# Four graph layers on one core: degrees of group 1 by TensorE, a second load queue, idle products on TensorE, the last store by graph, and a new order of fill and drain

## The chip, the cores and the metric

The kernel runs on one core of a Trainium2 chip. Five engines work on queues of their own: TensorE (PE in the profile, with PEld for its weight loads), VectorE (DVE), ScalarE (ACT), GpSimd (POOL) and SyncE (SP), which here only issues transfers. Each queue is strictly in order; the engines meet through semaphores. The metric is the device time in microseconds of one execution; the time before is the median of three runs, 603.62 us.

## What is computed

64 graphs of 128 nodes with 256 features, each with its own 128x128 matrix `adj` (entries not negative, mostly zero), go through four layers. Each has a residual and a layer norm.

```python
x = _layernorm(x + _L0_gnn_ref(x, adj, W0))   # relu([x, (adj @ x) / max(deg, eps)] @ W0.T), deg = adj.sum(-1)
x = _layernorm(x + _L1_gnn_ref(x, adj, ...))  # two hypergraph convolutions 256 -> 512 -> 256, relu and norm between, + x
x = _layernorm(x + _L2_gnn_ref(x, adj, ...))  # (adj @ (x @ W + b)) / deg
x = _layernorm(x + _L3_gnn_ref(x, adj, ...))  # attention with adj > 0.5 as mask, softmax over axis 1, elu
```

## The kernel before

**Tiling.** One graph fills the 128 partitions. Graphs are loaded and stored in groups of four (`GROUP`), 16 groups, with two buffers for each. A product of two features matrices is made of three: both factors are split into a rounded part (`_hi`) and a rest (`_lo`), and `split_product` adds hi*hi, hi*lo and lo*hi in PSUM. ScalarE makes the rounded part (`round_xt`, `round_z`, ...), VectorE or GpSimd the rest.

**Stages.** For each graph PE runs `l0_project` (6 products of 512 columns), `l0_aggregate`, `adjacency`, `conv1_aggregate`, `conv1_product`, `conv2_aggregate`, `conv2_product`, `l2_aggregate`, `l2_product`, `l3_sources`, `l3_aggregate` and `l3_product`. The other engines do norms and splits between them: a norm is `means` (VectorE), `variance` (ScalarE), `power` (GpSimd), and then GpSimd scales the next matrix by it (`scale_l0`, `scale_l1a`, `scale_l1b`).

**Order.** Each engine has one list, written out by hand as calls: `fill()`, 52 equal rounds of `step(s)`, and `drain()`. In a round, the stages work on different graphs. Within `fill()` and `drain()` the order is given line by line, and an engine that reaches a call whose inputs are missing holds up everything behind it on that engine.

**Preparation.** The fill also prepares the weights. ScalarE rounds the two halves of `w0` (`round_w0`), PE sums the columns of `w1` (`w1_column_sums`), VectorE centres it (`centre_w1`), ScalarE scales `w2_g` by gamma (`scale_w2`). VectorE forms `gamma_columns` and `beta_columns` from `w2_rows`; PE spreads them to rows (`w2_constant_rows`), and VectorE uses them in `keep_rows`. `layer_columns` (VectorE), `layer_constant_rows` (PE) and `keep_layer_rows` (VectorE) do the same for the last two layers.

**Degrees.** `an_t` is `adj` transposed, each column divided by its node's degree. For that the inverse degrees, one per partition, have to stand along the free axis of every partition. For group 0, PE transposes them (`first_degree_rows`) and VectorE multiplies (`first_an`). For every later group SP stores them to memory and loads them back to all partitions (`turn_degrees`), and GpSimd multiplies (`scale_adjacency`). `turn_degrees` waits on SP until its store has landed. For group 1 it stands ahead of the loads of group 2.

**Loads.** All transfers are issued by SP in one list: `xt_in` of graph 0, the two halves of `w0`, `identity`, adjacency of group 0, then the rest of group 0 and the other weights. `load_adj(n)` for n of 2 and more waits until group n - 2 has been used, `load_x(n)` until `l0_residual` of its last graph.

```python
sp.wait_ge(deg_stored, n * 16)              # turn_degrees: SP holds here until the store has landed
dve.wait_ge(w2_rows_loaded, 4 * 16)         # gamma_columns, beta_columns: w2, gamma, beta and b2, all four
```

Of the kernel before, what the change touches and what calls it, by code (L numbers as in the profile page):

```python
# [18 lines left out]
GROUP = 4  # L19

def build(nc, x, x_t, adj, adj_t, ident, w0_t, w1_t, b1, gamma_c, gamma, beta, w2_t, b2, w_l2, b_l2,
          w_l2_t, w_l3, w_l3_t, attn, w2, degrees_dram, out):
    G, P, _, F = x.shape
# [5 lines left out]
    with ExitStack() as ctx:  # L29
# [147 lines left out]
        w2_rows_loaded = sem("w2_rows_loaded")  # L177
        wl_loaded = sem("wl_loaded")
# [128 lines left out]
        def stage_from_group1(f, s, lag):  # L307

            if s - lag >= GROUP:
                stage(f, s, lag)  # L310
# [15 lines left out]
        def _(sp):  # L326
# [22 lines left out]
            def turn_degrees(n):  # L349
# [4 lines left out]
                sp.wait_ge(deg_stored, n * 16)  # L354
# [22 lines left out]
            for dst, src in ((w2_rows[:], w2), (gamma_row[:], gamma.partition_broadcast(P)),  # L377
                             (beta_row[:], beta.partition_broadcast(P)),
                             (b2_row[:], b2.partition_broadcast(P))):
                sp.dma_start(dst, src).then_inc(w2_rows_loaded, 16)  # L380
            for dst, src in ((attn_row[:], attn.partition_broadcast(P)), (wl3[:], w_l3), (wl3_t[:], w_l3_t),
# [3 lines left out]
            turn_degrees(1)  # L385
# [6 lines left out]
            for n in range(G - 4, G):  # L392
                store(n)
            for i in range(2):
                sp.wait_ge(stored[i], G // 2 * 16 + 16)
# [3 lines left out]
        def _(pe):  # L399
# [28 lines left out]
            def layer_constant_rows():  # L428

                pe.wait_ge(wl_cols_made, 1)  # L430
                pe.wait_ge(an_ready, GROUP)
# [8 lines left out]
            def first_degree_rows():  # L440


                pe.wait_ge(ident_loaded, 16)
                pe.wait_ge(deg_inverted, GROUP)
                for j in range(GROUP):
                    mm = pe.transpose(bank_l3[:, j * P:(j + 1) * P],
                                      deg_inv[:, 0, j:j + 1].to_broadcast([P, P]), identity[:])
                mm.then_inc(degree_rows_made, 1)

# [114 lines left out]
            def fill():  # L564
                l0_project(0)
                first_degree_rows()
                w1_column_sums()
                adjacency(0)
                l0_aggregate(0)
                adjacency(1)  # L570
                adjacency(2)
                l0_project(1)
                adjacency(3)
                l0_aggregate(1)
# [1625 lines left out]
```

## Time and profile before

| what | us |
|---|---|
| median of three runs | 603.62 (603.27 to 603.69) |
| profiled execution, own time | 602.01 |
| its span, first to last instruction | 600.2 |
| PE busy in the span | 568.6 |
| VectorE busy | 556.2 |
| ScalarE busy | 486.8 |
| GpSimd busy | 465.0 |

The profile is one execution. Idle time of PE tells most where the span is longer than the work: 31.6 us of the span lie outside PE's records, nearly all of them in the first 95 and the last 55 us. Between them PE has no gap. A second view is the granted clock of PE, which is at one of two levels, 1.0 (2.4 GHz) or 0.5 (1.2 GHz).

### The profile page before, as it was taken

The numbers are of one execution on the slowest core, as the hardware profiler recorded it, in microseconds if no ns is written. First come the engines' busy times: TensorE is split into PE (matmuls) and PEld (weight loads), VectorE is DVE, ScalarE is ACT, GpSimd is POOL, SyncE is SP. The second block draws the span as 40 slices with busy tenths as digits, with TensorE's granted clock in tenths as the row PEclk, the third lists the DMA queues.
The fourth block names the chain that finished last, engine by engine and source line by source line (L and its number), as shares of the span: only waits on it lengthen the run. The fifth ranks groups of instructions, "written<-read, shape, count | busy, mean of one in ns | idle before, by whom it ended". The sixth has DMA issues, their size and how long they took to land.

```text
span 600.2 us, 16523 instructions
## 1 busy us (share of the span) xinstructions
PE 568.6 (95%) x3924; PEld 519.1 (86%) x3924; DVE 556.2 (93%) x2320; ACT 486.8 (81%) x1563; POOL 465.0 (77%) x832
## 2 busy tenths in 40 slices
PE   4779999999999999999999999999999999999973
PEld 3568898999999999999999999999999999998962
DVE  4799989999999999999999999999999999999993
ACT  3366778888888888888888888888888888888784
POOL 3358866888888888888888888988888888888641
PEclk9799999999999999999999999999999999999995
DMA  8723031220312223120312312031221313000000
GB/s 280 247 65 98 2 89 37 73 89 7 120 37 79 83 72 89 49 81 33 122 39 73 89 72 89 3 123 37 73 88 71 90 31 95 37 3 36 2 35 36
DMA packets 18670, 43.10 MB, mean 72 GB/s; under 512 B 4112, under 2 KB 4752, under 8 KB 18576
## 3 DMA queue, kind: packets, MB, share of 16 engines
q1 hardware_dynamic: 18576, 42.05, 21.4%
q8 instruction: 34, 0.56, 0.4%
q14 instruction: 60, 0.49, 0.3%
HBM read 33.62 MB, written 8.42 MB: 70 GB/s over the span
## 4 chain that ended last, share of the span: by engine, by line
PE 83%; issue 4%; POOL 3%; SPq 3%; DMA 2%; DVE 2%; ACT 2%; POOLq 0%; DVEq 0%; ACTq 0%
PE bank_sh L485 9%; PE bank_conv L462 9%; PE bank_l L462 9%; PE bank_l L463 9%; PE bank_l L465 9%; PE bank_conv L463 9%; PE bank_conv L465 9%; PE bank_agg L485 8%; PE bank_l L485 5%; PE bank_l L480 4%; PE bank_adj L455 2%; DMA degrees_dram<-deg_inv 2%; PE bank_adj L536 1%; DMA at_in<-in_adj_cols 1%; POOL rstd_l L1913 1%
## 5 line engine op out<-in xcount | busy, mean ns | idle before, releaser
L1913 POOL TENSOR_TENSOR rstd_l<-var_eps_l,minus_half 128x1 f32<-128x1 f32 x192 | 114.0, 594 | 41.2 <-ACT squares_l L841 40.8
L841 ACT ACTIVATE squares_l<-y,shift_l 128x256 f32<-128x256 f32 x128 | 64.6, 505 | 18.1 <-DVE shift_l L1136 17.7
L462 PE MATMUL bank_l<-wl_hi,ax_hi 128*128 128x256 f32 x256 | 71.1, 301 | 1.5 <-DVE ax_lo L1419 0.9
L485 PEld LDWEIGHTS bank_sh<-s_l1a,h 128*128 128x128 f32 x512 | 66.5, 191 | 6.4 <-POOL s_l1a L1918 3.4
L485 PE MATMUL bank_sh<-s_l1a,h 128*128 128x128 f32 x512 | 67.9, 276 | 2.8 <-POOL s_l1a L1918 2.8
L1913 POOL TENSOR_TENSOR rstd_l1a<-var_eps_l1a,minus_half 128x1 f32<-128x1 f32 x64 | 39.6, 619 | 34.4 <-ACT squares_l1a L841 32.9
L463 PE MATMUL bank_l<-wl_lo,ax_hi 128*128 128x256 f32 x256 | 65.6, 280 | 0.0
L462 PE MATMUL bank_conv<-w_hi,sh_hi 128*128 128x256 f32 x256 | 63.3, 283 | 0.0
L463 PE MATMUL bank_conv<-w_lo,sh_hi 128*128 128x256 f32 x256 | 61.7, 277 | 0.0
L462 PE MATMUL bank_l<-w_hi,xt_hi 128*128 128x512 f32 x128 | 52.0, 406 | 8.5 <-DVE w_lo L1148 7.2
L793 ACT ACTIVATE sh_hi<-bank_sh 128x512 fp32r<-128x512 f32 x64 | 38.2, 597 | 25.2 <-PE bank_sh L485 24.9
L841 ACT ACTIVATE squares_l1a<-h,shift_l1a 128x512 f32<-128x512 f32 x64 | 46.3, 723 | 15.2 <-DVE shift_l1a L1136 15.0
L1961 POOL TENSOR_SCALAR s_rhs<-h_t,edge_inv 128x128 f32<-128x128 f32 x64 | 39.9, 625 | 22.7 <-DVE edge_inv L1293 22.7
L1918 POOL TENSOR_SCALAR s_l<-adj_sb,rstd_l 128x128 f32<-128x128 f32 x64 | 52.0, 812 | 5.4
L462 PE MATMUL bank_conv<-w_hi,z_hi 128*128 128x512 f32 x128 | 56.1, 439 | 0.0
L1443 DVE CUSTOM_DVE_ANT_0 junk<-y,wa_row 128x256 f32<-128x256 f32 x128 | 54.1, 422 | 0.0
L463 PE MATMUL bank_l<-w_lo,xt_hi 128*128 128x512 f32 x128 | 51.7, 404 | 0.0
L463 PE MATMUL bank_conv<-w_lo,z_hi 128*128 128x512 f32 x128 | 51.2, 400 | 0.0
L462 PEld LDWEIGHTS bank_conv<-w_hi,sh_hi 128*128 128x128 f32 x256 | 48.1, 188 | 3.3 <-DVE sh_lo L1366 0.9
L462 PEld LDWEIGHTS bank_l<-wl_hi,ax_hi 128*128 128x128 f32 x256 | 48.5, 189 | 2.7 <-DVE ax_lo L1412 1.2
L465 PE MATMUL bank_l<-wl_hi,ax_lo 128*128 128x256 f32 x256 | 50.8, 280 | 0.0
L463 PEld LDWEIGHTS bank_conv<-w_lo,sh_hi 128*128 128x128 f32 x256 | 48.1, 188 | 2.6
(140 smaller groups left out, 2113.2 us busy)
## 6 DMA issues: line engine op xcount, KB each, us to landing
out_x<-out_st SPq DMA_DIRECT2D x16, 512.0 KB, 4.9
xt_in<-in_x_feats SPq DMA_DIRECT2D x15, 512.0 KB, 3.8
x_in<-in_x_nodes SPq DMA_DIRECT2D x15, 512.0 KB, 4.7
a_in<-in_adj_rows SPq DMA_DIRECT2D x16, 256.0 KB, 2.7
at_in<-in_adj_cols SPq DMA_DIRECT2D x16, 256.0 KB, 3.2
deg_row<-degrees_dram SPq DMA_DIRECT2D x15, 256.0 KB, 4.0
w_raw<-in_w_t SPq DMA_DIRECT2D x2, 256.0 KB, 3.4
w<-in_w_t SPq DMA_DIRECT2D x1, 512.0 KB, 6.3
```

Source lines behind the costliest of these rows:

```text
L455: pe.matmul(bank_adj[:, 0:P + 2], h_t[:, i, j], s_rhs[:, i, j], start=True, stop=True).then_inc(adj_done, 1)
L462: pe.matmul(psum, hi[c], w_hi[:, c], start=(c == 0), stop=False)
L463: pe.matmul(psum, hi[c], w_lo[:, c], start=False, stop=False)
L465: mm = pe.matmul(psum, lo[c], w_hi[:, c], start=False, stop=(c == n - 1))
L480: pe.matmul(bank_l0[:, 0:F], an_t[:, g // GROUP % 2, g % GROUP], pb_sb[:, g % 2], start=False, stop=True, skip_group_check=True).then_inc( ...
L485: mm = pe.matmul(chunk(psum, c), chunk(stationary, c), moving, start=True, stop=True)
L793: act.activation(sh_hi[:, g % 2], bank_sh[:], ACT.Copy).then_inc(sh_rounded, 1)
L841: act.activation(squares[n][:, r], Y[n][:, r], ACT.Square, scale=WIDTH[n] ** -0.5, bias=shift[n][:, r:r + 1], accum_out=var_eps[n][:, r:r ...
L1443: dve.tensor_tensor_reduce(junk[:, r, a], y2[:, r], wa_row[:, a], 1.0, 0.0, ALU.mult, ALU.add, wh_y2[:, r, a:a + 1]).then_inc(ready, 1)
L1913: pool.tensor_tensor(rstd[n][:, r:r + 1], var_eps[n][:, r:r + 1], minus_half[:], ALU.pow).then_inc(rstd_ready[n], 1)
L1918: pool.tensor_scalar(dst, matrix, rstd[n][:, g % 2:g % 2 + 1], None, ALU.mult)\
L1961: pool.tensor_scalar(s_rhs[:, i, j, 0:P], h_t[:, i, j], edge_inv[:, i, j:j + 1], None, ALU.mult).then_inc(s_rhs_ready, 1)
```

## The change

- **Degrees of group 1** are turned by PE too: `first_degree_rows(1)` into `bank_l2`, and `first_an(1)` on VectorE for all four graphs. SP's `turn_degrees(1)` and GpSimd's `scale_adjacency(4)` to `(7)` are gone. The counts that later groups wait for are lowered by one.
- **`w0`**: its second half and `identity` are issued by ScalarE at the head of its list and no longer by SP.
- **`beta` and `b2`** get semaphores of their own. `gamma_columns` waits for two transfers, `beta_columns` for three, `keep_rows` for `b2`.
- **Idle products**: `keep_warm(n)` issues n products of 128 columns of ones into `bank_l2`, 11 ahead of `l0_project(0)` and 7 behind it. Nothing reads them.
- **The last group** is stored by graph, four transfers of 128 KB, each as soon as its graph is done.
- **The lists** of `fill()` and `drain()` of all four engines are written in another order. `step(s)` is the same.

```diff
-                sp.wait_ge(deg_stored, n * 16)
+                sp.wait_ge(deg_stored, (n - 1) * 16)
...
-            for c in range(KT):
-                sp.dma_start(w0_raw[:, c], w0_t[:, c]).then_inc(w0_loaded[c], 16)
-            sp.dma_start(identity[:], ident).then_inc(ident_loaded, 16)
+            sp.dma_start(w0_raw[:, 0], w0_t[:, 0]).then_inc(w0_loaded[0], 16)
...
             load_x(1)
-            turn_degrees(1)
             for n in range(2, G):
...
-            for n in range(G - 4, G):
+            for n in range(G - 4, G - 1):
                 store(n)
+            for j in range(GROUP):
+                sp.wait_ge(out_ready, GRAPHS - GROUP + j + 1)
+                sp.dma_start(out[G - 1][:, j], out_st[:, 1, j]).then_inc(stored[1], 16)
...
-            def first_degree_rows():
+            def first_degree_rows(n):
                 pe.wait_ge(ident_loaded, 16)
-                pe.wait_ge(deg_inverted, GROUP)
+                pe.wait_ge(deg_inverted, GROUP * (n + 1))
+                psum = (bank_l3, bank_l2)[n]
...
+            def keep_warm(n):
+                pe.wait_ge(consts_set, CONSTS)
+                for _ in range(n):
+                    pe.matmul(bank_l2[:, 0:P], ones_col[:].to_broadcast([P, P]),
+                              ones_col[:].to_broadcast([P, P]), start=True, stop=True)
...
             def fill():
+                keep_warm(11)
                 l0_project(0)
-                first_degree_rows()
+                keep_warm(7)
+                first_degree_rows(0)
                 w1_column_sums()
...
+            act.dma_start(w0_raw[:, 1], w0_t[:, 1]).then_inc(w0_loaded[1], 16)
+            act.dma_start(identity[:], ident).then_inc(ident_loaded, 16)
             fill()
...
             def gamma_columns():
-                dve.wait_ge(w2_rows_loaded, 4 * 16)
+                dve.wait_ge(w2_rows_loaded, 2 * 16)
...
             def beta_columns():
-                dve.wait_ge(w2_rows_loaded, 4 * 16)
+                dve.wait_ge(w2_rows_loaded, 2 * 16)
+                dve.wait_ge(beta_loaded, 16)
...
             def scale_adjacency(g):
-                pool.wait_ge(deg_row_loaded[i], (g // (2 * GROUP) + i) * 16)
+                pool.wait_ge(deg_row_loaded[i], g // (2 * GROUP) * 16)
```

Line numbers in the lists below are those of each kernel's own file, so equal work has another line before and after. The first place is SP's list behind the first loads. `xt_in` and `x_in` there are `load_x(1)`, `degrees_dram` and `deg_row` are `turn_degrees`, `a_in` and `at_in` are `load_adj`. Before:

```order
L346 DMA xt_in<-in_x_feats 128x1024
L347 DMA x_in<-in_x_nodes 128x1024
L353 DMA degrees_dram<-deg_inv 128x4 [waits deg_inverted]
L355 DMA deg_row<-degrees_dram 128x512 [waits deg_stored]
L337 DMA a_in<-in_adj_rows 128x512 [waits w_col_ready,h_ready,penalty_ready,an_ready,deg_sum]
L338 DMA at_in<-in_adj_cols 128x512
L346 DMA xt_in<-in_x_feats 128x1024 [waits y_l0_ready,xt_split]
```

The same place after the change:

```order
L348 DMA xt_in<-in_x_feats 128x1024
L349 DMA x_in<-in_x_nodes 128x1024
L339 DMA a_in<-in_adj_rows 128x512 [waits w_col_ready,h_ready,penalty_ready,an_ready,deg_sum]
L340 DMA at_in<-in_adj_cols 128x512
L348 DMA xt_in<-in_x_feats 128x1024 [waits y_l0_ready,xt_split]
L349 DMA x_in<-in_x_nodes 128x1024
L355 DMA degrees_dram<-deg_inv 128x4 [waits deg_inverted]
L357 DMA deg_row<-degrees_dram 128x512 [waits deg_stored]
```

The loads of group 2 (`a_in`, `at_in`) have moved ahead of the first store of degrees, which is now that of group 2.

The second place is PE's list around `l0_project(2)` (the run of products `w_hi,xt_hi` to `w_hi,xt_lo` into `bank_l`). `bank_adj` is `adjacency`, `pb_sb,an_t` is `l0_aggregate`, `bank_agg` is `conv1_aggregate`, `identity,w_cols` is `w2_constant_rows`. Before:

```order
L455 MATMUL bank_adj<-s_rhs,h_t 128x130
L480 MATMUL bank_l<-pb_sb,an_t 128x256
L485 MATMUL bank_agg<-s_l,y 128x128 x2
L462 MATMUL bank_l<-w_hi,xt_hi 128x512
L463 MATMUL bank_l<-w_lo,xt_hi 128x512
L462 MATMUL bank_l<-w_hi,xt_hi 128x512
L463 MATMUL bank_l<-w_lo,xt_hi 128x512
L465 MATMUL bank_l<-w_hi,xt_lo 128x512 x2
L462 MATMUL bank_conv<-w_hi,z_hi 128x512
```

After:

```order
L464 MATMUL bank_adj<-s_rhs,h_t 128x130
L489 MATMUL bank_l<-pb_sb,an_t 128x256
L464 MATMUL bank_adj<-s_rhs,h_t 128x130
L494 MATMUL bank_agg<-s_l,y 128x128 x2
L424 MATMUL bank_sh<-identity,w_cols 128x128 x2
L426 MATMUL bank_conv<-identity,w_cols 128x128 x2
L471 MATMUL bank_l<-w_hi,xt_hi 128x512
L472 MATMUL bank_l<-w_lo,xt_hi 128x512
L471 MATMUL bank_l<-w_hi,xt_hi 128x512
L472 MATMUL bank_l<-w_lo,xt_hi 128x512
L474 MATMUL bank_l<-w_hi,xt_lo 128x512 x2
```

`w2_constant_rows` has moved from behind `conv1_product(0)` to ahead of `l0_project(2)`.

The third place is VectorE's list around `conv1_bias(0)` (the row that writes `u`). `wa_cols` and `wl_sums` are `layer_columns`, `b_row<-b_row` to `w_g` is `keep_rows`, `shift_l1a` is `means(0, "l1a")`. Before:

```order
L1176 ISA junk,wa_cols<-wl,attn_row 128x256
L1176 ISA wa_cols 128x1
L1194 TENSOR_REDUCE wl_sums<-wl_t 128x2
L1195 TENSOR_REDUCE wl_sums<-wl_t 128x2
L1358 SCALAR_TENSOR_TENSOR u<-bank_conv,dn,b_row 128x512
L1206 TENSOR_SCALAR b_row<-b_row 128x256
L1207 TENSOR_SCALAR w_beta_row<-bank_conv 128x256
L1154 SCALAR_TENSOR_TENSOR w_g<-bank_sh,w_g 128x256 x4
L1136 TENSOR_SCALAR shift_l1a<-y_sum_l1a 128x1
```

After:

```order
L1375 SCALAR_TENSOR_TENSOR u<-bank_conv,dn,b_row 128x512
L1190 ISA junk,wa_cols<-wl,attn_row 128x256
L1190 ISA wa_cols 128x1
L1190 ISA junk,wa_cols<-wl,attn_row 128x256
L1190 ISA wa_cols 128x1
L1190 ISA junk,wa_cols<-wl,attn_row 128x256
L1190 ISA wa_cols 128x1
L1190 ISA junk,wa_cols<-wl,attn_row 128x256
L1190 ISA wa_cols 128x1
L1209 TENSOR_REDUCE wl_sums<-wl_t 128x2
L1210 TENSOR_REDUCE wl_sums<-wl_t 128x2
L1150 TENSOR_SCALAR shift_l1a<-y_sum_l1a 128x1
```

`keep_rows` has moved ahead of `conv1_bias(0)`, and `layer_columns` from ahead of it to behind it.

## Rows read from the trace of the kernel before

**Rows 1.** The page's head.

```profile
span 600.2 us, 16523 instructions
```

**Rows 2.** Busy time by stretch: stretch, length, engines (records), granted clock, DMA share, GB/s.

```profile
30.00:40.00 10.00, 6.72 (x42) 5.33 (x41) 9.19 (x26) 6.64 (x20) 5.71 (x10) 1.00 0.16 58
40.00:50.00 10.00, 9.07 (x60) 7.74 (x59) 10.00 (x36) 5.54 (x16) 5.66 (x9) 1.00 0.41 110
50.00:60.00 10.00, 10.00 (x63) 8.61 (x64) 8.92 (x40) 7.80 (x27) 9.90 (x17) 1.00 0.25 76
60.00:70.00 10.00, 9.00 (x65) 8.22 (x64) 9.08 (x33) 6.36 (x21) 9.33 (x17) 1.00 0.01 2
70.00:80.00 10.00, 10.00 (x70) 9.20 (x70) 9.17 (x38) 9.58 (x30) 7.07 (x15) 1.00 0.31 105
80.00:90.00 10.00, 10.00 (x70) 9.22 (x69) 8.95 (x33) 6.64 (x21) 5.95 (x13) 1.00 0.16 30
100.00:200.00 100.00, 100.00 (x713) 92.70 (x712) 96.97 (x413) 86.41 (x282) 84.94 (x153) 1.00 0.20 67
```

**Rows 3.** The chain that ended last, two pieces: start, length, what.

```profile
16.52 10.79 DMA degrees_dram<-deg_inv
...
28.22 4.15 DMA at_in<-in_adj_cols
```

**Rows 4.** Timeline of PE: start, length, instruction, records; idle before and releaser.

```profile
22.76 0.77 PE L462 MATMUL bank_l<-w_hi,xt_hi 128*128 128x512 f32 x1 [0.65 <-DVE y L1338]
...
27.17 1.03 PE L465 MATMUL bank_conv<-w_hi,z_lo 128*128 128x512 f32 x2
...
36.26 1.16 PE L485 MATMUL bank_sh<-s_l1a,h 128*128 128x128 f32 x8 [2.78 <-POOL s_l1a L1918]
```

**Rows 5.** Timeline of ScalarE in the fill.

```profile
16.69 1.70 ACT L782 ACTIVATE w_g<-w_g,gamma_col 128x256 f32<-128x256 f32 x4 [1.53 <-DMA w_g<-in_w_t]
...
32.47 0.21 ACT L743 ACTIVATE s_rhs<-at_in 128x4 f32<-128x4 f32 x1
...
33.53 0.71 ACT L841 ACTIVATE squares_l1a<-h,shift_l1a 128x512 f32<-128x512 f32 x1
```

**Rows 6.** Timeline of VectorE in the fill.

```profile
20.96 0.69 DVE L1176 CUSTOM_DVE_ANT_0 out_st<-w_rows,gamma_row 128x512 f32<-128x512 f32 x1 [2.85 <-DMA b_row<-in_b]
...
24.79 0.43 DVE L1176 CUSTOM_DVE_ANT_0 junk<-wl,attn_row 128x256 f32<-128x256 f32 x1
...
28.24 0.75 DVE L1358 SCALAR_TENSOR_TENSOR u<-bank_conv,dn,b_row 128x512 f32<-128x512 f32 x1 [0.69 <-PE bank_conv L465]
...
31.27 0.15 DVE L1136 TENSOR_SCALAR shift_l1a<-y_sum_l1a 128x1 f32<-128x1 f32 x1
```

**Rows 7.** PE and transfers in short stretches: busy, granted clock, DMA share, GB/s.

```profile
4.00:6.00 2.00, 0.00 (x0) 1.00 0.77 214
...
10.00:11.00 1.00, 1.00 (x6) 1.00 1.01 400
...
24.00:26.00 2.00, 2.00 (x6) 0.50 0.35 135
```

**Rows 8.** SP's store and load of the degrees of group 2; GpSimd later.

```profile
43.48 0.43 SPq L353 DMA_DIRECT2D degrees_dram<-deg_inv  x1
...
47.87 0.33 SPq L355 DMA_DIRECT2D deg_row<-degrees_dram  x1
...
52.65 1.08 POOL L1913 TENSOR_TENSOR rstd_l<-var_eps_l,minus_half 128x1 f32<-128x1 f32 x2
```

**Rows 9.** Issue to landing, 2 KB stores of degrees (median) and 512 KB stores.

```profile
degrees_dram<-deg_inv SPq DMA_DIRECT2D x15, 2.0 KB, 1.6
...
DMA to landing us min/median/max: 2.6/4.9/5.6
```

**Rows 10.** Timeline of ScalarE near the end.

```profile
587.89 0.60 ACT L857 ACTIVATE out_st<-y,shift_std,rstd_l 128x256 f32<-128x256 f32 x1
588.40 0.39 ACT L815 ACTIVATE p_att<-em_att,nm_att 128x128 f32<-128x128 f32 x1
```

More of the change, by code:

```diff
@@ L972, in fill @@
+                variance(4, "l1b")
+                leaky(2)
+                variance(7, "l0")
+                round_z(6)
+                round_sh(5)
                 variance(1, "l3")
-                variance(5, "l1a")
                 exp_att(2)
-                variance(4, "l1b")
+                round_xt(10)
+                keep_pb(8)
                 shift_l3(1)
-                variance(7, "l0")
                 norm_l3(1)
-                round_xt(10)
-                round_z(6)
                 round_ax3(2)
-                keep_pb(8)
@@ L1016, in drain @@
                 shift_l3(55)
-                variance(61, "l0")
-                norm_l3(54)
+                leaky(57)
+                variance(60, "l1a")
+                exp_att(57)
+                variance(56, "l3")
+                round_z(61)
                 norm_l3(55)
-                relu_u(60)
-                leaky(57)
+                keep_pb(62)
+                shift_l3(56)
+                norm_l3(56)
+                scale_x3(58)
                 variance(59, "l1b")
-                exp_att(57)
@@ L1037, in drain @@
+                round_sh(60)
+                variance(61, "l1a")
+                exp_elu(57)
+                variance(62, "l0")
+                round_ax(59)
+                keep_pb(63)
+                variance(57, "l3")
+                shift_l3(57)
+                variance(60, "l1b")
                 round_z(62)
-                variance(61, "l1a")
-                shift_l3(56)
-                keep_pb(63)
-                norm_l3(56)
+                norm_l3(57)
                 round_ax3(58)
-                variance(60, "l1b")
+                round_sh(61)
@@ L1078, in drain @@
-                norm_l3(58)
-                variance(63, "l1b")
                 shift_l3(59)
                 exp_elu(60)
+                leaky(61)
                 norm_l3(59)
+                exp_att(61)
+                variance(60, "l3")
+                variance(63, "l1b")
+                shift_l3(60)
+                norm_l3(60)
                 round_ax3(61)
@@ L1600, in fill @@
                 node_rowsum(5)
+                node_clamp(7)
+                degrees(8)
+                l0_residual(3)
+                degree_clamp(8)
+                split_sh(1)
+                degree_inverse(8)
+                conv1_bias(2)
+                incidence(8)
+                beta_bias(2)
                 means(3, "l0")
-                split_z(2)
+                means(2, "l1a")
+                base_sum(2)
+                raw_degree_inverse(8)
                 split_wl()
-                node_clamp(7)
```

822 lines of the change are left out of this document (400 added, 422 removed).

## The prediction

> **What bounds the kernel now.** I read the busy time by stretch first. In the rounds PE is busy without a gap, 100.00 of 100 us at the full clock, and VectorE 96.97 [rows 2]. `step(s)` is not changed, so what the change can win lies in the fill and the drain. In the fill PE is busy 6.72 us between 30 and 40, 9.07 between 40 and 50 and 9.00 between 60 and 70 [rows 2]; from there on it runs nearly solid. So the end of the fill comes earlier by as much as PE's last long stall ends earlier, unless new stalls follow.
>
> Next I read what released PE, in its timeline. `l0_project(2)` and `conv1_product(0)`, twelve products of 512 columns, run from 22.76 to about 28.0 (the last two start at 27.17, 0.43 us apart); at 24 to 26 the granted clock is 0.50, the 1.2 GHz level [rows 4, 7]. The longest stall, 2.78 us, ends at 36.26 with `conv2_aggregate(0)` [rows 4]. I take that row as the mark for the fill.
>
> The chain of waits names what stands behind the marks. SP held from 16.52 for 10.79 us for the 2 KB store of the degrees of group 1, which lay behind all the other loads, and only then loaded the adjacency of group 2, 4.15 us more [rows 3]. ScalarE met that load at 32.47 and so ran `variance(0, "l1a")` only at 33.53, although its mean was out at 31.27 [rows 5, 6]. VectorE stood 2.85 us before 20.96 for `b2`, which `gamma_columns` doesn't read [rows 6].
>
> **The front, to 21 us.** Eleven idle products end before `l0_project(0)`, so they delay nothing; they may bring it to the full clock, and the second half of `w0` is issued 0.9 us sooner (two issues of SP, 0.45 us each, in front of it). I count neither: ScalarE's `scale_w2` waits for `w_g` until 16.69 [rows 5], and what PE does earlier ends in front of that wait. `keep_rows` and the copies behind it cover the gain; if `w_g` came at once, about 1 us of it would show. `w_g` itself comes earlier by 0 to 0.94, since SP issues two transfers less ahead of it. At 4 to 6 us the transfers moved 214 GB/s, at 10 to 11 400 [rows 7], so issuing is what limits at first, and I take 0.7.
>
> The Trainium skill, "DMA: Bandwidth & Descriptors", section "Issuing engines are not separate DMA queues", says that transfers issued from several engines share the same 16 DMA engines and that only the issuing time is saved, usually little. By it this term is at most the issuing time and rather small, and the sum would be some 0.3 us less; the rows with 214 and 400 GB/s speak for the larger value here.
>
> From here on, times in the new order are a replay: each engine's new list, with the durations of the old timeline and the waits that the lists contain. `scale_w2` ends at 15.99 + 1.70 = 17.69. Behind it on ScalarE now stand `round_xt(3)`, `keep_pb(1)` and `variance(0, "l0")`, 1.3 us together, then a power and a scaling on GpSimd, 1.2: `conv1_aggregate(0)` at 20.2. VectorE's extra `first_an(1)`, 0.69 us, falls into the 2.85 us in which it waited before [rows 6]. That wait is gone: `beta_columns` and `gamma_columns`, four reductions of 0.62, end at about 20.3 where the second pair ended near 23.9. `first_degree_rows(1)`, four transposes, falls into idle time of PE.
>
> **To the mark.** PE runs `w2_constant_rows` at 20.7. Its products may be at the low clock, as these same twelve were before; PE again has several gaps between 15 and 20. At that clock: 0.9 for four transposes and 5.25 for the twelve products [rows 4], end at 26.85; at the full clock half of it, end at 23.8. I take the low clock, as the nearest row is this same place, and keep both ends. VectorE then needs 0.67 for `conv1_bias(0)` and 2.75 for `layer_columns` (24.79 to 27.54, when it went idle 0.69 before 28.24 [rows 6]), which has moved between it and the mean: 30.35. From variance to the mark it was 2.73 (33.53 to 36.26 [rows 4, 5]) with a power of 1.08; the usual one is 0.57, so 2.2. The mark is at **32.65** instead of 36.26, 3.6 earlier. At the full clock it is at 29.8, 6.4 earlier. Of this, `adjacency(7)`, 0.23, is moved behind the mark: **3.4**, or 6.2.
>
> Neither the degrees' round trip nor the loads of group 2 are in this path any more: the loads are issued at about 15.5, behind 1 MB of `load_x(1)`, and land before 28, and `edge_weights(8)`, which waits for them, stands behind `keep_adj(7)` now. GpSimd loses four multiplications of 0.55, in a stretch where it is not the bound.
>
> **Behind the mark.** PE's work is the same, with 1.9 us of idle time in it from 40 to 90 [rows 2]. VectorE is the closer limit: at the mean it is ahead by only 31.27 - 30.35 = 0.9. It has been idle 0.8 us between 30 and 50 and 3.9 between 50 and 90 [rows 2], so it can make up 4.7 at most, and it needs 2.5 of these to follow PE. I let it: 3.4 stays. Between 0.9 + 0.8 = 1.7 and 3.4 + 1.9 = 5.3 all is possible at the low clock.
>
> **The drain.** Most of it is a reordering of equal work with PE and VectorE nearly full, and I count the reordering at zero within 0.7 either way (`l3_product(60)`, six products of 256 columns, now stands ahead of `conv2_product(63)`, which the last graph needs; before, it filled a gap behind it). What is sure is at the end. `exp_att(63)` at 588.40 stood behind `norm_l3(61)` [rows 10], which is now ahead of `leaky(63)`: 0.4. The last store shrinks from 512 to 128 KB. The fastest 512 KB store landed in 2.6, and 2 KB take 1.6 [rows 9]: 0 to 1.0, and I take 0.6. Sum for the drain **0.9** (0 to 1.7).
>
> The same page, section "Anatomy of one DMA", gives a fixed cost of about 2.0 us for a transfer (stated for the path through GpSimd). By that the store would save an estimated 0.45 and the sum 0.15 less; the row of 1.6 here is below it.
>
> **The sum.** 3.4 + 0.9 = 4.3. The profiled execution took 602.01 (its span 600.2 [rows 1] and 1.8 around it), which gives 597.7 for its like. The median of the runs is 1.6 above it; against the median I expect 603.62 - 4.3 = **599.3**.
>
> **The rivals.**
> - *The clock stays up* through `l0_project(2)`: for it speaks that the idle products and fewer gaps keep PE busier early on; against it that the gaps between 15 and 20 are still there. The fill wins 6.2, in all 7.1: 596.5. Chance 0.2.
> - *VectorE takes the bound.* It is at 10.00 of 10 between 40 and 50 [rows 2], and is only 0.9 ahead. If it makes up just the 0.8 of idle time, the fill wins 1.7, in all 2.6: 601.0. Chance 0.2.
> - *Slower: GpSimd meets the degrees of group 2 too early.* `scale_adjacency(8)` has moved from behind `scale_edges(10)` to right behind `power(0, "l2")`, which ran at 52.65 [rows 8] and would come at about 50. `degree_inverse(8)` comes later than before, at about 42; with 1 MB of `load_x(2)` ahead of its store the round trip took 4.4 (43.48 to 47.87 [rows 8]); the load back I take at the 4.15 of an adjacency load [rows 3], so the row lands at about 51. A stall of about 1 us is hidden in the gap of PE at 63, and is in the range. But GpSimd's whole queue stands behind it, the scores, splits and edges. Should the store meet a full queue, as that of group 1 did, and take 10.8 [rows 3], the row lands at 57 and GpSimd stands 7 us, of which the fill's 3.4 pay only half: 603.62 + 7.3 - 4.3 - 1.0 = 605.6. From a stall of 5.3 on the change is slower. Chance 0.08.
> - *Nothing of it arrives*: the drain's reordering costs 0.7 and `w_g` doesn't come earlier, and VectorE limits: gain 0.5 to 1, within what can't be told from no change. Chance 0.07.
>
> **How the numbers follow.** The forecast has 0.45, its own range 598.0 to 600.8. No more than 2 in 10 lie outside 596.2 to 602.4: most of the slower rival, part of the fourth, and a little below. 0.2% of this time is 1.2 us, about what a measurement can tell from no change. Faster by more: the forecast, the clock, and most of the second rival, 0.83. Same 0.09, slower 0.08.
>
> **What would show it.** `conv2_aggregate(0)` near 32.6 (29.8 if the clock held), the granted clock of the stretch 21 to 27, ScalarE free of the wait at 32.47, VectorE's `gamma_columns` ending near 20.3, no wait of GpSimd for `deg_row` over 1 us, the rounds at the same pace, and the last store landing about 2 us after its issue. The prediction is wrong if PE reaches the rounds less than 2 us or more than 6 us earlier, or if the drain, from the end of the rounds on, is longer than before.

## The result, and the profile after

The changed kernel takes 601.58 us (median of 10 runs), the kernel before 603.97 in the same runs: a ratio of 0.9964 (0.9949 to 0.9978), 2.2 us less by the ratio, 2.4 by the medians. Forecast were 599.3 us, 4.3 less: about half of that gain is missing, and the measured time lies above the forecast's own range of 598.0 to 600.8.

The profiled execution took 600.75 us, with a span of 599.0, against 602.01 and 600.2 before. The page's head and the busy time by stretch, answering to [rows 1, 2] (stretch, length; PE, PEld, VectorE, ScalarE, GpSimd busy with records; granted clock, DMA share, GB/s):

```profile
span 599.0 us, 16601 instructions
```

```profile
30.00:40.00 10.00, 8.44 (x51) 6.77 (x50) 8.96 (x31) 4.90 (x15) 5.29 (x7) 1.00 0.00 1
40.00:50.00 10.00, 9.60 (x57) 7.98 (x56) 9.69 (x36) 6.37 (x20) 7.96 (x13) 1.00 0.62 183
60.00:70.00 10.00, 9.45 (x69) 8.66 (x68) 8.53 (x34) 8.09 (x28) 7.89 (x14) 1.00 0.01 2
...
570.00:580.00 10.00, 7.95 (x60) 6.97 (x59) 9.49 (x43) 8.06 (x26) 6.20 (x13) 1.00 0.13 53
580.00:590.00 10.00, 7.17 (x32) 6.36 (x31) 5.63 (x25) 5.45 (x16) 2.69 (x6) 0.67 0.09 28
```

The fill is fuller, as meant: PE 8.44 instead of 6.72 between 30 and 40. But at 570 to 580, where PE was 9.56 busy before, it is 7.95. Of this, part is only that the kernel is ahead there (`fill_only`, with the old drain, has 8.57); what the drain costs is read from the table below. PE's timeline, answering to [rows 4]:

```profile
22.31 0.47 PE L471 MATMUL bank_l<-w_hi,xt_hi 128*128 128x512 f32 x1
...
24.72 0.63 PE L474 MATMUL bank_conv<-w_hi,z_lo 128*128 128x512 f32 x2
...
32.44 1.16 PE L494 MATMUL bank_sh<-s_l1a,h 128*128 128x128 f32 x8 [1.03 <-POOL s_l1a L1936]
```

The mark, `conv2_aggregate(0)`, is at 32.44 (36.26 before), almost where it was forecast (32.65). The clock, though, is up: `l0_project(2)` starts with 0.47 us for a product, not 0.77. SP, ScalarE and VectorE, answering to [rows 3, 8], [rows 5] and [rows 6]:

```profile
14.14 0.70 SPq L339 DMA_DIRECT2D a_in<-in_adj_rows  x1
...
41.21 0.33 SPq L355 DMA_DIRECT2D degrees_dram<-deg_inv  x1
45.12 0.33 SPq L357 DMA_DIRECT2D deg_row<-degrees_dram  x1
```

```profile
15.52 1.71 ACT L794 ACTIVATE w_g<-w_g,gamma_col 128x256 f32<-128x256 f32 x4
...
28.96 0.72 ACT L853 ACTIVATE squares_l1a<-h,shift_l1a 128x512 f32<-128x512 f32 x1 [0.67 <-DVE shift_l1a L1150]
...
36.68 0.21 ACT L755 ACTIVATE s_rhs<-at_in 128x4 f32<-128x4 f32 x1
```

```profile
19.11 0.71 DVE L1190 CUSTOM_DVE_ANT_0 out_st<-w_rows,beta_row 128x512 f32<-128x512 f32 x1
...
25.39 0.75 DVE L1375 SCALAR_TENSOR_TENSOR u<-bank_conv,dn,b_row 128x512 f32<-128x512 f32 x1 [0.44 <-PE bank_conv L474]
...
28.79 0.14 DVE L1150 TENSOR_SCALAR shift_l1a<-y_sum_l1a 128x1 f32<-128x1 f32 x1
```

The loads of group 2 go out at 14.14 instead of 27.84, and `edge_weights(8)` at 36.68 holds nobody. `scale_w2` runs at 15.52 without a wait, and VectorE begins its columns at 19.11 without one for `b2`. The degrees of group 2 make their round trip in 3.9 us (41.21 to 45.12).

**Where the lead goes.** The next table tells how much earlier than in the first trace of the kernel before a step starts (us, minus is later): the mark from PE's timeline, the other steps from VectorE's. The names are those of the experiments below; "end" is the difference of the spans.

| kernel | mark | conv1_bias(10) | conv1_bias(59) | l1_residual(63) | l2_residual(63) | end |
|---|---|---|---|---|---|---|
| changed | 3.8 | 3.8 | 2.85 | 0.7 | -0.2 | 1.2 |
| changed, again | 3.8 | 3.7 | 3.0 | 0.9 | 0.7 | 2.1 |
| before, again | 0.3 | -1.1 | -1.7 | -1.8 | -1.9 | -1.9 |
| fill_only | 2.2 | 2.7 | 1.8 | 1.65 | 1.6 | 1.5 |
| drain_only | 0.1 | -2.4 | -2.4 | -4.5 | -4.75 | -3.4 |
| no_warm | 2.3 | 2.25 | 1.5 | -0.6 | -1.5 | -0.1 |
| parts_only | 2.45 | 2.8 | 1.9 | 1.95 | 1.95 | 1.8 |
| best2 | 2.4 | 2.4 | 1.4 | 1.3 | 1.3 | 2.2 |
| best4 | 4.9 | 4.5 | 3.6 | 3.5 | 3.5 | 4.5 |

Three things stand in it. Every kernel with the new drain lists loses 2.1 us between `conv1_bias(59)` and `l1_residual(63)`; those with the old lists lose 0.2 at most. Behind `l2_residual(63)` the new end wins 1.4 (from -0.2 to 1.2, from 0.7 to 2.1). And between `conv1_bias(10)` and `conv1_bias(59)`, that is in the rounds, every lead in the table shrinks by 0.7 to 1.05 (in the traces not shown by 0.4 to 1.35), though `step(s)` is the same; the kernel before, run again, falls back by 0.6 there and `drain_only` by nothing.

The leads hang on which trace of the kernel before they are taken against. Against its second trace, which ended 1.9 us later, the changed kernel's two traces end 3.1 and 4.0 us earlier instead of 1.2 and 2.1; the 2.4 of the medians lies between. The loss in the drain is much the same against both, 2.1 and 2.0.

### The profile page after: what moved, and what is told of

Its sections match the earlier page's. It is cut to its first block, busy times and chain, and to the rows that moved or that the text cites. A ratio compares the mean times of both kernels' runs of the same rounds, so it can differ in the third digit from the quotient of the medians.

```text
span 599.0 us, 16601 instructions
## 1 busy us (share of the span) xinstructions
PE 575.1 (96%) x3964; PEld 524.0 (87%) x3964; DVE 557.5 (93%) x2321; ACT 489.2 (82%) x1563; POOL 469.7 (78%) x828
## 4 chain that ended last, share of the span: by engine, by line
PE 77%; POOL 8%; issue 7%; DVE 5%; ACT 2%; DMA 1%; DVEq 0%; POOLq 0%; SPq 0%; ACTq 0%
PE bank_l L471 8%; PE bank_l L472 8%; PE bank_l L474 8%; PE bank_conv L471 8%; PE bank_conv L472 8%; PE bank_conv L474 8%; PE bank_sh L494 8%; PE bank_agg L494 8%; PE bank_l L494 4%; PE bank_l L489 4%; PE bank_adj L464 2%; POOL rstd_l L1931 2%; PE bank_adj L545 1%; POOL rstd_l1a L1931 1%; POOL an_l1b L1936 1%
## 5 line engine op out<-in xcount | busy, mean ns | idle before, releaser
L1931 POOL TENSOR_TENSOR rstd_l<-var_eps_l,minus_half 128x1 f32<-128x1 f32 x192 | 116.0, 604 | 34.8 <-ACT squares_l L853 33.9
L1931 POOL TENSOR_TENSOR rstd_l1a<-var_eps_l1a,minus_half 128x1 f32<-128x1 f32 x64 | 41.9, 655 | 32.7 <-ACT squares_l1a L853 29.8
L1936 POOL TENSOR_SCALAR s_l<-adj_sb,rstd_l 128x128 f32<-128x128 f32 x64 | 55.3, 864 | 5.7
L1986 POOL TENSOR_TENSOR xt_lo<-xt_in,xt_hi 128x256 fp32r<-128x256 f32 x64 | 47.9, 749 | 9.7 <-ACT xt_hi L770 9.7
L1375 DVE SCALAR_TENSOR_TENSOR u<-bank_conv,dn,b_row 128x512 f32<-128x512 f32 x64 | 47.3, 739 | 4.2 <-PE bank_conv L474 2.4
```

What stands on the lines that cost most here:

```text
L1375: dve.scalar_tensor_tensor(out=u[:, r], in0=bank_conv1[:], scalar=dn[:, s:s + 1], in1=b1_row[:], op0=ALU.mult, op1=ALU.add)\
L1931: pool.tensor_tensor(rstd[n][:, r:r + 1], var_eps[n][:, r:r + 1], minus_half[:], ALU.pow).then_inc(rstd_ready[n], 1)
L1936: pool.tensor_scalar(dst, matrix, rstd[n][:, g % 2:g % 2 + 1], None, ALU.mult)\
L1986: pool.tensor_tensor(xt_lo[:, r], xt_in[:, g // GROUP % 2, g % GROUP], xt_hi[:, r].bitcast(F32), ALU.subtract).then_inc(xt_split, 1)
```

## The experiments

Ratios are to the kernel before: 6 to 12 runs of each kernel beside 16 to 27 of the kernel before on the same chip. Two kernels are told apart only where their intervals don't overlap.

| kernel | ratio | 95% interval |
|---|---|---|
| changed, again | 0.9962 | 0.9947 to 0.9977 |
| fill_only | 0.9952 | 0.9934 to 0.9970 |
| drain_only | 1.0016 | 1.0004 to 1.0027 |
| no_warm | 0.9983 | 0.9972 to 0.9993 |
| one_store | 0.9977 | 0.9964 to 0.9990 |
| parts_only | 0.9954 | 0.9940 to 0.9969 |
| degrees_only | 0.9965 | 0.9953 to 0.9978 |
| queue_only | 0.9971 | 0.9956 to 0.9985 |
| warm_before | 1.0005 | 0.9993 to 1.0017 |
| sp_loads | 0.9961 | 0.9946 to 0.9976 |
| split_later | 0.9972 | 0.9957 to 0.9987 |
| tail60_back | 0.9985 | 0.9972 to 0.9997 |
| tail57_back | 1.0045 | 1.0030 to 1.0061 |
| best2 | 0.9927 | 0.9912 to 0.9942 |
| best3 | 0.9939 | 0.9921 to 0.9957 |
| best4 | 0.9922 | 0.9906 to 0.9939 |
| best5 | 0.9914 | 0.9891 to 0.9937 |

### Fill against drain

The changed kernel again, unaltered:

> The changed kernel once more, for a second trace beside the first. Theory (the new drain gives back what the new fill wins): 2 to 3 us under the kernel before; conv2_product and the residuals of graphs 10 to 55 are 3 to 4 us earlier than before in this trace too, and l2_residual(63) is less than 1 us earlier. Rival (the one trace was a chance run, with a low clock at 580 to 584 that is not the rule): the lead at l2_residual(63) is over 2 us and the span about 597.5.

`fill_only` has the new fill and the old `drain()` on all four engines; `drain_only` is the kernel before with the new `drain()` and the new stores:

```diff
 # fill_only, against the changed kernel; drain_only does the reverse to the kernel before
-            for n in range(G - 4, G - 1):
+            for n in range(G - 4, G):
                 store(n)
-            for j in range(GROUP):
-                sp.wait_ge(out_ready, GRAPHS - GROUP + j + 1)
-                sp.dma_start(out[G - 1][:, j], out_st[:, 1, j]).then_inc(stored[1], 16)
...
 # and the calls in drain() of TensorE, ScalarE, VectorE and GpSimd in the order of the kernel before
```

> The new fill, loads, degrees of group 1 and idle products, with the drain lists and the single last store of the kernel before. Theory (the new order of the drain loses 1.7 us and a low clock in it 1.3 more, the late gains there are 1.2): the fill's lead of about 2.9 to 3.8 us arrives, 2.9 to 3.8 under the kernel before, and so at or under the changed kernel. Rival (the lead melts in the rounds or is smaller in most runs, the drain costs nothing): 0.5 to 1.5 us under the kernel before, and over the changed kernel by the late gains of about 1.

> The kernel before with the new drain lists and the last group stored by graph. Theory: slower than the kernel before by 0.5 to 2 us, with l2_aggregate(63) 1 to 2 us later than before. Rival (the new drain is neutral, only the late gains remain): 0.9 to 1.2 us faster.

The new fill alone gives 0.48%, as much as the whole change (0.36 and 0.38%) within the intervals; the new drain alone costs 0.16%, with its late gains in it. The second trace of the changed kernel agrees with the first: the loss in the drain isn't chance. PE's stalls between 545 and 580 add up to 3.26 us in the new drain (0.48 in the kernel before). The four largest, with idle time and releaser in brackets:

```profile
548.16 0.50 PE L471 MATMUL bank_conv<-w_hi,z_hi 128*128 128x512 f32 x1 [0.65 <-DVE z_lo L1365]
...
564.96 1.16 PE L494 MATMUL bank_sh<-s_l1a,h 128*128 128x128 f32 x8 [0.62 <-POOL s_l1a L1936]
...
578.63 0.71 PE L494 MATMUL bank_l<-att_t,y 128*128 128x128 f32 x4 [1.07 <-DVE att_t L1488]
579.80 1.07 PE L494 MATMUL bank_agg<-an_l1b,y 128*128 128x128 f32 x4 [0.46 <-POOL an_l1b L1936]
```

The last two lie behind `l1_residual(63)`, which starts at 577.10, and so have no part in the 2.1 us lost ahead of it. What fills those 2.1 us is seen in the busy time (PE, PEld, VectorE, ScalarE, GpSimd) from the start of `conv1_bias(59)` to that of `l1_residual(63)`, before and after:

```profile
537.80:577.83 40.03, 39.47 (x280) 35.45 (x279) 38.21 (x157) 33.63 (x106) 28.02 (x50) 1.00 0.04 15
```

```profile
534.95:577.10 42.15, 40.35 (x287) 36.07 (x286) 40.24 (x162) 35.32 (x111) 28.25 (x51) 1.00 0.04 14
```

VectorE is busy 2.0 us longer and idle as long as before (1.8 and 1.9 us). PE is busy 0.9 longer, as `l3_product(60)` now stands there (with it moved back, in `tail60_back`, it is 39.47 again), and idle 1.2 longer. Of VectorE's calls, the new list has `elu_sum(60)`, `l3_residual(60)` and `means(60)` ahead of `l1_residual(63)`, where the old one had them behind it, and `att_inv(61)` the other way round: 1.2 us together. In the rest of the 2.0 the same calls take longer.

Which moved step does it? In the new lists the last steps of older graphs (`l3_product`, `elu_sum`, `l3_residual`, norm) stand further ahead, in front of the chain of graph 63. Two kernels put them back for one graph:

```diff
 # tail60_back (PE; the same for exp_elu, elu_sum, l3_residual, means, power and norm of graph 60)
-                l3_product(60)
                 l3_sources(61)
                 conv2_product(63)
                 l2_product(62)
+                l3_product(60)
```

> The changed kernel with the last steps of graph 60 (l3_product, exp_elu, elu_sum, l3_residual, means, power and norm) back behind the steps of graphs 62 and 63 that they stood behind before. Theory (old graphs' last steps, moved ahead of graph 63's chain, are what the drain loses): l2_aggregate(63) and the end 0.7 to 1.2 us earlier than in the changed kernel. Rival (the drain loses before that, through z_lo(61) and s_l1a(62), and this place has slack): the same time within 0.3 us.

```diff
 # tail57_back (PE; the same for the other engines' last steps of graph 57)
-                l3_product(57)
                 l0_project(63)
...
                 l0_aggregate(63)
+                l3_product(57)
```

> The changed kernel with the last steps of graph 57 (l3_product on TensorE, exp_elu, variance, shift and norm on ScalarE, elu_sum, l3_residual and means on VectorE, power on GpSimd) moved behind l0_aggregate(63) and l0_residual(63). Theory (the drain loses its first 1.0 us at l0_residual(63), since older graphs' last steps stand ahead of it): l0_residual(63) 0.7 to 1 us earlier against the lead of the rounds, and 0.4 to 1 us under the changed kernel. Rival (what is moved away is late elsewhere, as with graph 60): l0_residual(63) earlier, but the end the same or later.

Neither theory holds. With graph 60's steps moved, VectorE's busy time up to `l1_residual(63)` falls by 0.9 us, but its idle time rises by 0.5; the step loses 1.65 instead of 2.1, and the time is no better (0.9985). With graph 57's steps moved it is far worse: `conv1_bias(63)` loses 4.8 us against `conv1_bias(59)`, and the time is 0.45% over the kernel before. So it is shown that the new drain lists as a whole cost 2.1 us up to `l1_residual(63)`: `fill_only` and `best2` below don't lose them, `drain_only` does. That they go into VectorE's longer work ahead of that step is read from the traces. Which calls would have to move to get them back stays open; moving one graph's alone did not do it.

### The late gains

```diff
 # one_store: the changed kernel with the last group in one transfer
-            for n in range(G - 4, G - 1):
+            for n in range(G - 4, G):
                 store(n)
-            for j in range(GROUP):
...
```

> The changed kernel with its last group stored in one transfer of 512 KB, as before. Theory (the last store lands 0.75 us sooner by being 128 KB): 0.6 to 0.9 us over the changed kernel. Rival (the fixed part of a store is most of it): within 0.3 us of the changed kernel.

Against the changed kernel (0.9962 and 0.9964) this is 0.14% or 0.8 us more, the size that the theory says, but the intervals overlap. The traces show it more surely: from the start of the last norm to the end of the span it is 2.9 us (596.09 to 599.0), before 3.7 (596.53 to 600.2). The stores of the changed kernel in its last 25 us (issue to landing, us), answering to [rows 9], and `exp_att(63)`, answering to [rows 10]: it starts 0.37 us after ScalarE's work before it, for its own input, and not behind a norm:

```profile
out_x<-out_st SPq DMA_DIRECT2D x1, 512.0 KB, 2.6
out_x<-out_st SPq DMA_DIRECT2D x4, 128.0 KB, 1.8
```

```profile
587.89 0.40 ACT L827 ACTIVATE p_att<-em_att,nm_att 128x128 f32<-128x128 f32 x1 [0.37 <-DVE nm_att L1476]
```

### The parts of the fill

`parts_only` is the kernel before in its own order of fill and drain, with the degrees of group 1 by TensorE, the second queue and the split waits. `degrees_only` has the first of these, `queue_only` the other two. `sp_loads` is the changed kernel without the second queue.

```diff
 # degrees_only, against the kernel before
-            turn_degrees(1)
...
                 l0_project(1)
+                first_degree_rows(1)
...
                 count_edges(4)
+                first_an(1)
...
-                scale_adjacency(4)    # and 5 to 7
```

> The kernel before in its own order of fill and drain, with three parts of the change: degrees of group 1 by TensorE, the second load queue, the split waits for beta and b2. No idle products, one last store. Theory (these parts take the wait of ScalarE at edge_weights(8) away, the reordering and the clock do the rest): variance(0, l1a) follows its mean at once, conv2_aggregate(0) at about 34, 2 us earlier than before, and the time 1 to 2 us under the kernel before. Rival 1 (the order is all): mark at 36 and no gain. Rival 2 (the parts are all, the new order of the fill adds nothing): 2.5 us or more under the kernel before.

> The kernel before, in its own order, with the degrees of group 1 by TensorE and nothing else of the change: loads all from SP, waits for w2, gamma, beta and b2 not split. Theory (SP's long wait and the late load of group 2 were the stall): ScalarE no longer waits at edge_weights(8), conv2_aggregate(0) at 34 or earlier and 1.5 to 2.8 us under the kernel before, most of what the three parts together won. Rival (b2, the last of the four transfers, holds VectorE and so the mark): mark over 35.5 and under 1 us.

> The kernel before, in its own order, with the second load queue and the split waits for beta and b2 alone. Theory: gamma_columns no longer waits 2.85 us for b2, but SP still holds the loads of group 2 for the degrees: mark within 0.5 us of 36.3, time within 0.6 us of the kernel before. Rival: b2 and the issue order are what held the fill, 1 us or more under the kernel before.

```diff
 # sp_loads, against the changed kernel
-            sp.dma_start(w0_raw[:, 0], w0_t[:, 0]).then_inc(w0_loaded[0], 16)
+            for c in range(KT):
+                sp.dma_start(w0_raw[:, c], w0_t[:, c]).then_inc(w0_loaded[c], 16)
+            sp.dma_start(identity[:], ident).then_inc(ident_loaded, 16)
...
-            act.dma_start(w0_raw[:, 1], w0_t[:, 1]).then_inc(w0_loaded[1], 16)
-            act.dma_start(identity[:], ident).then_inc(ident_loaded, 16)
```

> The changed kernel with the second half of w0 and identity issued by SP again. Theory (the two queues share one bandwidth: with ScalarE's queue xt_in of graph 0 landed in 3.8 us instead of 2.4 and l0_project(0) began at 7.7 instead of 7.2): l0_project(0) begins at 7.2 or earlier, and the mark stays within 0.5 us of 32.4, since behind it VectorE's list sets the pace: the same time within 0.7 us. Rival (the second queue frees SP by 0.9 us and all later loads come so much earlier, which the mark follows): mark 0.7 to 1 us later and the time 0.5 to 1 us more.

The parts alone give 0.46%, as much as `fill_only`'s 0.48%: the second rival is nearer than the theory, and the new order of the fill adds nothing that these runs can tell. The degrees alone give 0.35%. `queue_only` gave 0.29%, against the theory: SP still waits for the degrees, and both ScalarE and GpSimd meet that wait,

```profile
30.58 0.21 ACT L743 ACTIVATE s_rhs<-at_in 128x4 f32<-128x4 f32 x1 [0.84 <-DMA at_in<-in_adj_cols]
```

```profile
29.25 0.71 POOL L1959 TENSOR_TENSOR an_t<-at_in,deg_row 128x128 f32<-128x128 f32 x1 [2.85 <-DMA deg_row<-degrees_dram]
```

but SP reaches its store 0.5 us sooner, the trip is 9.4 us (16.02 to 25.45) instead of 10.8 (10.5 to 11.2 in the four traces with SP's old list), and the mark is at 34.36. In the changed kernel, which no longer has that trip, the second queue is worth nothing that shows: `sp_loads` has its mark at 32.39 and the ratio 0.9961. It even starts sooner, `l0_project(0)` at 7.29 instead of 7.69, since with two queues at once the first 128 KB of `xt_in` land in 3.8 us, before in 2.4. The trace so agrees with the Trainium skill, "DMA: Bandwidth & Descriptors", "Issuing engines are not separate DMA queues": transfers issued by several engines interleave on the same 16 DMA engines.

### What sets the mark

In the traces of both kernels the first `power(0, "l1a")` on GpSimd is slow, and it ends 0.41 to 0.43 us after VectorE's `split_w2` (the row that writes `w_lo` from `w_g`), though before VectorE began first and after GpSimd. Before, VectorE and GpSimd:

```profile
33.66 1.42 DVE L1169 SCALAR_TENSOR_TENSOR w_lo<-w_g,w_hi 128x1024 fp32r<-128x1024 f32 x1 [0.43 <-ACT w_hi L788]
```

```profile
34.41 1.08 POOL L1913 TENSOR_TENSOR rstd_l1a<-var_eps_l1a,minus_half 128x1 f32<-128x1 f32 x1 [0.41 <-ACT squares_l1a L841]
```

After, with a later power of the same kind:

```profile
30.03 1.22 DVE L1183 SCALAR_TENSOR_TENSOR w_lo<-w_g,w_hi 128x1024 fp32r<-128x1024 f32 x1
```

```profile
29.85 1.83 POOL L1931 TENSOR_TENSOR rstd_l1a<-var_eps_l1a,minus_half 128x1 f32<-128x1 f32 x1 [1.60 <-ACT squares_l1a L853]
...
37.25 0.57 POOL L1931 TENSOR_TENSOR rstd_l1a<-var_eps_l1a,minus_half 128x1 f32<-128x1 f32 x1
```

Before, `split_w2` ends at 35.08 and the power at 35.49; after, 31.25 and 31.68. `split_later` moves that one step:

```diff
-                split_w2()
                 l0_residual(2)
                 conv1_bias(1)
+                split_w2()
```

> The changed kernel with split_w2 on VectorE moved from ahead of l0_residual(2) to behind conv1_bias(1). Theory (the first power(0, l1a) on GpSimd cannot read while VectorE runs split_w2, 1.22 us on two operands in SBUF, and ends 0.42 after it, whatever the order): that power takes 0.6 instead of 1.83 us, conv2_aggregate(0) comes at about 31.2 instead of 32.45, 1.2 us earlier, and the time falls by 0.5 to 1.2 us against the changed kernel. Rival (the power is slow for another reason, its first use or the records of GpSimd): still 1.8 us, mark at 32.4, same time.

Its GpSimd, VectorE and PE:

```profile
30.30 0.69 POOL L1931 TENSOR_TENSOR rstd_l1a<-var_eps_l1a,minus_half 128x1 f32<-128x1 f32 x1 [1.60 <-ACT squares_l1a L853]
```

```profile
32.57 1.22 DVE L1183 SCALAR_TENSOR_TENSOR w_lo<-w_g,w_hi 128x1024 fp32r<-128x1024 f32 x1
```

```profile
35.41 0.39 PE L471 MATMUL bank_conv<-w_hi,sh_hi 128*128 128x256 f32 x1 [0.88 <-DVE sh_lo L1383]
```

The power takes 0.69 instead of 1.83 us, so it is shown that GpSimd stands while VectorE runs that step. The mark, at 31.75, follows the power's start by 1.45 us instead of 2.59. The time does not follow (0.9972): PE now waits 0.88 us for `sh_lo`, presumably as VectorE's work is the same and only its order differs. The Trainium skill, "SBUF — State Buffer", "SBUF: two separate sides", gives the rule: VectorE and GpSimd share a pair of ports, and between a VectorE instruction with two inputs in SBUF and a GpSimd instruction that reads SBUF, the one that starts first has the pair for its whole length and the other fully blocks. The traces agree that one blocks the other. On who goes first the changed kernel's trace differs: by the records GpSimd began 0.18 us before VectorE (29.85 and 30.03) and was held all the same.

### Idle products and the clock

```diff
 # no_warm, against the changed kernel; warm_before adds both calls to the kernel before
-                keep_warm(11)
                 l0_project(0)
-                keep_warm(7)
```

> The changed kernel without its 18 idle products. Theory (they keep the clock up through l0_project(2) and conv1_product(0)): the granted clock is 0.50 for some 7 us between 18 and 30, conv2_aggregate(0) comes 2 to 3 us later than in the changed kernel, and the time rises by 1 to 3 us. Rival (the shorter gaps of the new order keep it up alone): clock at 1.00, same mark and same time within 0.5 us.

> The kernel before with the idle products alone, 11 ahead of and 7 behind l0_project(0). Theory (they keep the clock up in the fill also with the old gaps, but SP and ScalarE hold the mark): clock at 1.00 from 20 to 28 in the trace, l0_project(2) and conv1_product(0) 2.6 us shorter, but conv2_aggregate(0) within 0.5 us of 36.3 since variance(0, l1a) still waits for edge_weights(8): time within 0.6 us of the kernel before. Rival (the clock alone is worth the 1.3 us that no_warm lost): 1 to 1.5 us under the kernel before.

> The kernel before once more, for a second trace. If the low clock of the fill changes from execution to execution, it lasts another time than the 6.8 us of the first trace, at another place; if it belongs to the order, 21.2 to 28.0 again. Either way split_w2 ends 1.18 us ahead of conv2_aggregate(0).

The granted clock (third column from the right) at 21 to 24 us, of the changed kernel, `no_warm` and the kernel before again; the last row is the latter's 36 to 40:

```profile
21.00:24.00 3.00, 2.19 (x11) 1.83 (x12) 3.00 (x17) 1.00 (x4) 1.05 (x2) 1.00 1.00 385
```

```profile
21.00:24.00 3.00, 2.18 (x10) 1.79 (x9) 3.00 (x16) 0.99 (x3) 0.74 (x2) 0.66 1.01 391
```

```profile
21.00:24.00 3.00, 2.65 (x8) 2.35 (x9) 2.60 (x15) 0.87 (x3) 0.73 (x2) 0.50 0.94 361
36.00:40.00 4.00, 4.00 (x15) 3.41 (x16) 3.31 (x15) 2.00 (x7) 1.14 (x3) 0.58 0.02 4
```

Without the idle products the time is 0.2% more, as expected, though the intervals just overlap. The clock was low for 3.4 us, where some 7 were expected, and the mark came 1.6 us later, at 34.0, where 2 to 3 were. In the old order they do nothing (1.0005), and against the theory the clock is low there at 20 to 27 and again at 36 to 40. Nor are they sure in the new: of the twelve traces with them there, `fill_only`, `best2`, `best3` and `tail57_back` ran at 0.50 from about 8 to 11, and `one_store` and `best5` from about 22 to 26, where `no_warm` did; the mark of `one_store` is at 33.88. So one trace doesn't show that the idle products keep the clock up. The kernel before, run again, was low for 6.8 and 3.4 us in its fill, in its first trace for 6.8 alone; that execution took 604.15 against 602.01. So the low clock varies with the execution as well as with the order, and the trace from which I worked was of one of the faster executions.

### Versions that beat both

`best2` joins the new fill and stores with the old drain lists and moves `norm_l3(61)` behind `exp_att(63)`. `best3` also moves `variance(61)` and `shift_l3(61)` behind `exp_att(63)`, and VectorE's `l3_residual(61)` and `means(61)` behind `src_weight(63)`. `best4` is `best2` with the move of `split_later`, `best5` is `best4` without the second queue.

```diff
 # best2, ScalarE's drain(), against the kernel before
-                norm_l3(61)
                 exp_att(63)
+                norm_l3(61)
```

> The changed kernel with the drain lists of the kernel before, the last group still stored by graph, and norm_l3(61) moved behind exp_att(63) on ScalarE. Theory (the new drain order loses 2.1 us, the late part wins 1.4): 1.5 to 2.2 us under the changed kernel, and so 4 to 4.5 under the kernel before, with the span about 596.5 where the clock of the fill holds. Rival (the late gain comes only together with the new drain order, because graph 63 has less work beside it there): the same as fill_only, 2.5 to 3 under the kernel before.

> The earlier combination (new fill, drain lists of before, last group stored by graph) with two more steps out of the way of graph 63: l3_residual(61) and means(61, l3) on VectorE behind dst_weight(63), and variance(61, l3), shift_l3(61), norm_l3(61) on ScalarE behind exp_att(63). Theory (between l2_residual(63) and exp_att(63), 4.44 us in that combination and 3.9 in the changed kernel, these are what stands in the way): 0.4 to 0.6 us under the combination, 4.8 to 5.2 under the kernel before. Rival (the time there is the chain of graph 63 itself, on GpSimd): within 0.2 us of the combination.

> The combination of the new fill, the drain lists of before, the last group stored by graph and norm_l3(61) behind exp_att(63), with split_w2 moved in the same way. Theory: 0.5 to 1.2 us under that combination, about 5 to 5.5 under the kernel before. Rival (VectorE takes the bound behind the mark and the lead melts): within 0.3 us of the combination, 4 to 4.5 under the kernel before.

> The second combination (with split_w2 moved) with the second half of w0 and identity issued by SP again. Theory: the same time as that combination within 0.7 us, 4 to 5.4 under the kernel before. Rival: 0.5 to 1 us more.

All four are 0.6 to 0.9% under the kernel before, twice the change's gain, and can't be told from one another. `best2`'s theory holds: it is 2.2 us under the changed kernel, with intervals apart, and without the drain's loss the late gain adds to the fill's. `best3`'s and `best4`'s further steps bring nothing that shows. `best4` in its best trace has a span of 595.7.

## Why the prediction missed by half

- **The fill, 3.4: the size came out, the working did not, and that is luck.** The lead at `conv1_bias(10)` is 3.8 and 3.7. Three errors cancel in the mark. The four reductions were not done at 20.3: the first began at 19.11, they ended at 21.7, and `w2_constant_rows` began 1.1 us late. The clock was forecast low and stayed up, so `conv1_product(0)` ended at 25.35 all the same, instead of 26.85. Against that the first power took 1.83 us where I put 0.57: `split_w2`, which the new order sets beside it, was not in my sum. Nor do the runs show that the new order was needed: `parts_only`, in the old one, wins as much.
- **The idle products, at nothing**: `no_warm` puts them at 0.2%, at the edge of what these intervals can tell.
- **`w_g` earlier by 0.7**: `scale_w2` does begin 0.7 sooner than in `sp_loads` (15.52 and 16.23), but the mark is the same (32.44 and 32.39): the sum gains nothing by it. The smaller value that the prediction set beside it was nearer.
- **SP, the degrees and ScalarE's wait**: right, as `degrees_only` shows, but the rows that the prediction quotes show it badly. In that trace the load landed at 32.37, when ScalarE came free at 32.33, and the variance then stood behind `round_w2` (32.59, 1.04 us). In the second trace of the kernel before ScalarE waits 1.07 us for the same load. GpSimd, too, had 0.5 us more to wait for `split_w2` before.
- **The rounds, no change**: the lead shrank by 0.95 and 0.7. The kernel before, run again, also lost 0.6 against its first trace, in the same lists. How much of it the change causes is not settled.
- **The drain, 0.9: this step failed.** "I count the reordering at zero within 0.7 either way" stood in the prediction, though it named VectorE as nearly full and `l3_product(60)` as moved ahead of the last graph. The runs show 2.1 us lost up to `l1_residual(63)`, with VectorE busy 2.0 longer ahead of it, and then 0.2 more up to `l2_residual(63)`, or 0.9 in the profiled execution, where the clock fell early (0.67 in the stretch 580 to 590). The late part won 1.4 instead of 0.9 (its terms, 0.4 and 0.6, add up to 1.0): `exp_att(63)` 0.7 for 0.4, in its place behind `l2_residual(63)`, and the store 0.75 for 0.6. Together that is -0.9 in the second trace and -1.6 in the profiled one instead of +0.9. By the prediction's own sign of being wrong: from `conv1_bias(59)` to the end it takes 63.4 and 64.0 us, before 62.4.
- **The sum**: 3.7 less 0.7 in the rounds less 0.9 in the drain gives the 2.1 by which the second trace ends earlier; with 3.8, 0.95 and 1.6 the profiled one ends 1.2 earlier. That 2.1 is so near the measured gain owes something to the trace of the kernel before that it is taken against. What was missing lay not in the fill, whose lists were replayed line by line, but in the drain, whose lists were not.
- **The rivals**: the clock did stay up, but the price (a mark at 29.8; by the same steps it is 29.6) left out the late reductions and `split_w2`. The rival of VectorE as the bound has the number nearest to the measured time, 601.0, by another way: it lets the fill win only 1.7. The slower case by GpSimd did not come: the row of degrees was asked for at 45.12 and GpSimd first used it at 50.3, without a wait.

## What to carry to other kernels

A reordering of nearly full engines is not worth zero until each engine's list has been replayed: here a drain rewritten by hand cost 2.1 of the 3.8 us that the fill had won, and joining the new fill and the late gains with the old drain doubled the gain. Split a large change where its stages meet and time the halves; a lead per graph, read off one engine's timeline against the kernel before, shows in one table where it is lost. Take more than one trace of the kernel before for it: two of them lay as far apart as the change is worth. Where an instruction on GpSimd is slower than its like, look for a long VectorE instruction with two inputs in SBUF beside it, before looking at GpSimd.

## What the hardware showed unexpectedly

The first `power(0, "l1a")` ended 0.41 to 0.43 us after `split_w2` in the traces of both kernels and in those of `queue_only`, `degrees_only`, `parts_only`, `no_warm`, `drain_only` and `warm_before`, with lengths from 0.89 to 1.83 us; alone it took 0.69. The low clock in the fill lasted from 0 to 10.2 us by order and execution. In four of the nine traces with the new drain lists, or these with a few steps moved, it also fell for 3.4 us at about 580 to 585, ahead of its last fall; in none of the eleven with the old lists did it. With it the changed lists lost 0.9 us between `l1_residual(63)` and `l2_residual(63)`, without it 0.2 (0.9 in `tail60_back`, whose order differs there). Two executions of the kernel before differed by 2.1 us, almost as much as the change is worth. Two load queues at once made the first load land later (3.8 us for 2.4).
